# A state-space and mixture-of-experts layer: a second PSUM bank for two expert products, decay of all steps in SBUF

### Which function is being tuned?

```python
# x: 4 x 1024 x 256;  D_INNER 512, D_STATE 16;  32 experts of 256 -> 128 -> 256
def step(h, inp):                       # state space, over time
    dt, bt, ct, xt = inp
    dA = jnp.exp(dt[:, :, None] * A[None])                      # decay
    h = dA * h + dt[:, :, None] * bt[:, None, :] * xt[:, :, None]   # h = decay*h + u
    y = jnp.einsum('bds,bs->bd', h, ct) + D * xt
    return (h, y)

gate = silu(jnp.einsum('th,ehi->eti', x, Wg) + bg[:, None, :])  # experts
up = jnp.einsum('th,ehi->eti', x, Wu) + bu[:, None, :]
down = jnp.einsum('eti,eih->eth', gate * up, Wd) + bd[:, None, :]
routed = jnp.einsum('te,eth->th', w_full, down)                 # w_full: top 8 of 32
```

### What does the change do?

Steps 32 to 127 write their decay to `decay_sb` in SBUF, as the first 32 did, so their scans read decay and u both from SBUF. The two banks p_u then are free once the turned chunks are over: p_u[0] becomes the second bank of gate/up, p_u[1] the second of down. Gate/up and down of a pair now wait for what the pair before last left. The second pair waits once for the scans of the turned steps.

```diff
--- before.py
+++ after.py
@@ -216,6 +216,7 @@
         p_x = bank("p_x")
         p_gu = bank("p_gu")
         p_dn = bank("p_dn")
+        gu_banks, dn_banks = [p_gu, p_u[0]], [p_dn, p_u[1]]
 
 
         row_store = nc.dram_tensor("row_store", [TOKENS, ROW], F32).ap()
@@ -823,14 +824,13 @@
                 if m % (G * NS) == 0:
                     act.wait_ge(S["delta"], c + 1)
                 wait(act, S["scan"], m - 1)
-                target = decay_sb[:, g % 2, :] if turned(c) else p_u[g % 2][:, :]
-                act.activation(target, delta[c % 2][:, g, :], ACT.Exp, scale=a_neg[:, s * G + g:s * G + g + 1])\
+                act.activation(decay_sb[:, g % 2, :], delta[c % 2][:, g, :], ACT.Exp, scale=a_neg[:, s * G + g:s * G + g + 1])\
                    .then_inc(S["decay"], 1)
 
             def gate(q):
                 act.wait_ge(S["gu"], q + 1)
                 wait(act, S["gated"], q - 1)
-                act.activation(gate_tanh[q % 2], p_gu[:, 0:2 * NI], ACT.Tanh, scale=0.5).then_inc(S["gate_tanh"], 1)
+                act.activation(gate_tanh[q % 2], gu_banks[q % 2][:, 0:2 * NI], ACT.Tanh, scale=0.5).then_inc(S["gate_tanh"], 1)
 
             def take_xg(q):
                 act.wait_ge(S["x_turned"], q + 1)
@@ -843,7 +843,7 @@
                 for j in range(2):
                     if q >= 2:
                         act.wait_ge(S_added[j], 16 * (adds_before[2 * q - 4 + j] + 1))
-                    act.activation(y_rows[q % 2][:, j, :], p_dn[:, j * DM:(j + 1) * DM], ACT.Copy,
+                    act.activation(y_rows[q % 2][:, j, :], dn_banks[q % 2][:, j * DM:(j + 1) * DM], ACT.Copy,
                                    scale=w_col[:, q % COL_RING, j:j + 1]).then_inc(S["y_rows"], 1)
 
             for r in range(ROUNDS):
@@ -1175,12 +1175,12 @@
                 dve.wait_ge(S["decay"], G * n + g + 1)
                 if turned(c):
                     dve.wait_ge(S["u"], G * n + g + 1)
-                    decay, u = decay_sb[:, g % 2, :], p_u[g % 2][:, :]
+                    u = p_u[g % 2][:, :]
                 else:
                     m = 2 * n + g // 2
                     if g % 2 == 0:
                         dve.wait_ge(S["uP"], 2 * (n - TURNED_STEPS) + g // 2 + 1)
-                    decay, u = p_u[g % 2][:, :], u_area[:, (m % U_HALVES) * 2 + g % 2, :]
+                    u = u_area[:, (m % U_HALVES) * 2 + g % 2, :]
                 if g == 0 and n >= 2:
                     dve.wait_ge(S["hT"], TT * (n - 1))
                     wait(dve, S["h_kept"], h_kept_before(n - 1))
@@ -1190,7 +1190,7 @@
                     if g == 0:
                         dve.wait_ge(S["h_kept"], h_kept_before((c - 1) * NS + s + 1))
                     initial = h_kept[:, s, g:g + 1]
-                dve.tensor_tensor_scan(h[n % 2][:, g, :], decay, u, initial, ALU.mult, ALU.add).then_inc(S["scan"], 1)
+                dve.tensor_tensor_scan(h[n % 2][:, g, :], decay_sb[:, g % 2, :], u, initial, ALU.mult, ALU.add).then_inc(S["scan"], 1)
 
             def add_y(n, t):
                 c, s = divmod(n, NS)
@@ -1208,11 +1208,11 @@
             def gated_up(q):
                 dve.wait_ge(S["gate_tanh"], q + 1)
                 wait(dve, S["hid"], q)
-                dve.scalar_tensor_tensor(out=gated, in0=gate_tanh[q % 2], scalar=1.0, in1=p_gu[:, 0:2 * NI],
+                dve.scalar_tensor_tensor(out=gated, in0=gate_tanh[q % 2], scalar=1.0, in1=gu_banks[q % 2][:, 0:2 * NI],
                                          op0=ALU.add, op1=ALU.mult).then_inc(S["gated"], 1)
                 dve.wait_ge(S["gated"], q + 1)
                 wait(dve, S["down"], q - 1)
-                dve.tensor_tensor(hid[q % 2], gated, p_gu[:, 2 * NI:4 * NI], ALU.mult).then_inc(S["hid"], 1)
+                dve.tensor_tensor(hid[q % 2], gated, gu_banks[q % 2][:, 2 * NI:4 * NI], ALU.mult).then_inc(S["hid"], 1)
 
             for r in range(ROUNDS):
                 if r < CHUNKS:
@@ -1479,10 +1479,12 @@
             def gate_up(q, j):
                 if j == 0:
                     pe.wait_ge(S["xgT"], q + 1)
-                    wait(pe, S["hid"], q)
+                    wait(pe, S["hid"], q - 1)
+                    if q == 1:
+                        pe.wait_ge(S["scan"], G * TURNED_STEPS)
                     both = expert_of[:, 2 * q:2 * q + 2].rearrange("e (t o) -> e t o", o=1).broadcast_to([2 * NE, 2, P])
                     for i in range(2):
-                        pe.matmul(p_gu[:, i * 2 * NI:(i + 1) * 2 * NI], expert_b[:, i * NI:(i + 1) * NI], both,
+                        pe.matmul(gu_banks[q % 2][:, i * 2 * NI:(i + 1) * 2 * NI], expert_b[:, i * NI:(i + 1) * NI], both,
                                   start=(i == 0), stop=False, skip_group_check=True)
                 tile = 2 * q + j
                 w = w_tile[tile % W_RING]
@@ -1490,7 +1492,7 @@
                 for i in range(2):
                     for k in range(KM):
                         at = (2 * i + k) * NI
-                        mm = pe.matmul(p_gu[:, i * 2 * NI + j * P:i * 2 * NI + (j + 1) * P], w[:, at:at + NI],
+                        mm = pe.matmul(gu_banks[q % 2][:, i * 2 * NI + j * P:i * 2 * NI + (j + 1) * P], w[:, at:at + NI],
                                        xgT[q % 2][:, k, j * P:(j + 1) * P], start=False,
                                        stop=(j == 1 and i == 1 and k == 1), skip_group_check=True)
                 if j == 1:
@@ -1498,9 +1500,9 @@
 
             def down(q):
                 pe.wait_ge(S["hid"], q + 1)
-                wait(pe, S["y_rows"], 2 * q)
+                wait(pe, S["y_rows"], 2 * (q - 1))
                 for j in range(2):
-                    mm = pe.matmul(p_dn[:, j * DM:(j + 1) * DM], hid[q % 2][:, j * P:(j + 1) * P],
+                    mm = pe.matmul(dn_banks[q % 2][:, j * DM:(j + 1) * DM], hid[q % 2][:, j * P:(j + 1) * P],
                                    w_tile[(2 * q + j) % W_RING][:, GU_COLS:W_COLS], start=True, stop=True)
                 mm.then_inc(S["down"], 1)
 
```

### Where does the old version spend its time?

How to read it: one execution, slowest core, us unless ns; L and a number is a source line. 1 busy time by engine, 2 the same in 40 slices (tenths; PEclk the granted TensorE clock), 3 DMA queues, 4 the chain that set the end, 5 groups by cost and what they waited for, 6 DMA issues and landing times.

```text
span 2206.7 us, 28148 instructions
## 1 busy us (share of the span) xinstructions
PE 1581.6 (72%) x8172; PEld 1197.9 (54%) x8172; DVE 1360.5 (62%) x1894; ACT 921.2 (42%) x1698; POOL 1369.3 (62%) x982
## 2 busy tenths in 40 slices
PE   6765774866477768867678767787676876869765
PEld 4433443643345557645566555765556754567554
DVE  4646865886567466565665665665746557566674
ACT  1325754575325344343443434434344344444431
POOL 1114787777675577646766667665666656666681
PEclk9577977988788888988889989798888997879976
DMA  4443332434144557656667666676566765657654
GB/s 169 140 154 136 115 135 98 129 106 137 73 141 104 124 140 172 147 129 155 133 149 156 148 140 150 147 172 142 134 136 143 180 142 125 144 134 171 156 118 86
DMA packets 263557, 303.99 MB, mean 138 GB/s; under 512 B 100701, under 2 KB 203582, under 8 KB 262430
## 3 DMA queue, kind: packets, MB, share of 16 engines
q1 hardware_dynamic: 203230, 213.26, 33.3%
q0 software_dynamic: 60176, 88.94, 21.8%
HBM read 203.36 MB, written 107.25 MB: 141 GB/s over the span
## 4 chain that ended last, share of the span: by engine, by line
PE 31%; issue 16%; POOL 13%; DVE 12%; DMA 6%; ACT 5%; DVEq 0%; POOLq 0%; ACTq 0%; SPq 0%
PE p_gu L1493 9%; POOL u_area L600 6%; DMA out_y<-y_rows,token_of 5%; DVE h L1193 4%; PE p_h L1457 4%; POOL slot_store L548 4%; PE p_dn L1503 3%; PE p_side L1360 3%; DVE y L1205 2%; PE p_side L1351 2%; PE p_gu L1485 2%; PE p_x L1475 2%; DVE scratch L1126 1%; DVE area L1211 1%; PE p_side L1370 1%
## 5 line engine op out<-in xcount | busy, mean ns | idle before, releaser
L1205 DVE SCALAR_TENSOR_TENSOR y<-p_h,bcT,y 128x512 f32<-128x512 f32 x512 | 375.7, 734 | 291.9 <-PE p_h L1457 291.3
L600 POOL TENSOR_TENSOR u_area<-du,chosen_b 128x1024 f32<-128x1024 f32 x192 | 525.4, 2798 | 39.7 <-DVE du L1156 15.4
L576 POOL DMA_INDIRECT out_y<-y_rows,token_of x144 | 237.2, 1647 | 433.8 <-ACT y_rows L846 396.4
L827 ACT ACTIVATE p_u<-delta,a_neg 128x512 f32<-128x512 f32 x384 | 264.4, 689 | 384.5 <-DVE h L1193 383.7
L1457 PE MATMUL p_h<-ident,h 128*128 128x128 f32 x2048 | 334.6, 303 | 87.2 <-DVE h L1193 71.9
L1493 PE MATMUL p_gu<-area 128*128 128x128 f32 x2304 | 388.2, 324 | 0.0
L1493 PEld LDWEIGHTS p_gu<-area 128*128 128x128 f32 x2304 | 349.1, 232 | 34.2 <-issue 20.4
L1457 PEld LDWEIGHTS p_h<-ident,h 128*128 128x128 f32 x2048 | 273.6, 158 | 134.3 <-DVE h L1193 103.0
L548 POOL DMA_INDIRECT slot_store<-row_ring,slot_of x256 | 252.1, 985 | 74.9 <-issue 74.1
L1485 PE MATMUL p_gu<-expert_of,expert_b 64*128 64x256 f32 x288 | 76.5, 350 | 264.4 <-DVE area L1215 263.9
L576 POOL DMA_INDIRECT odd_sum<-y_rows,token_of x144 | 226.9, 1576 | 50.2 <-issue 41.3
(11 more groups left out here) (182 smaller groups left out, 2246.6 us busy)
## 6 DMA issues: line engine op xcount, KB each, us to landing
area<-in_expert_w SPq DMA_DIRECT2D x288, 384.0 KB, 3.3
row_ring<-slot_store SPq DMA_DIRECT2D x144, 256.0 KB, 4.3
chosen_b<-b_store SPq DMA_DIRECT2D x96, 256.0 KB, 4.4
x_row<-row_store SPq DMA_DIRECT2D x8, 580.0 KB, 6.7
slot_store<-spare_row SPq DMA_DIRECT2D x1, 4640.0 KB, 17.4
row_ring<-row_store SPq DMA_DIRECT2D x8, 580.0 KB, 4.9
w_col<-slot_store SPq DMA_DIRECT2D x288, 0.5 KB, 3.2
odd_sum<-spare_row SPq DMA_DIRECT2D x1, 4224.0 KB, 27.8
```

The lines of the kernel that those rows point to most:

```text
L576: pool.indirect_dma_start((io["out"], odd_sum)[j][:, :], bass.IndirectOffsetOnAxis(ap=token_of[:, k, j:j + 1].bitcast(U32), axis=0), y_row ...
L600: pool.tensor_tensor(u_area[:, area_at:area_at + 2, :], du[:, blocks, :], b_all[k].rearrange("p (o t) -> p o t", o=1).broadcast_to([P, 2, T]),
L827: act.activation(target, delta[c % 2][:, g, :], ACT.Exp, scale=a_neg[:, s * G + g:s * G + g + 1])\
L1205: dve.scalar_tensor_tensor(out=tile, in0=p_h[t % 2][:, :], scalar=bcT[c % 2][:, t, NS + s:NS + s + 1], in1=tile, op0=ALU.mult, op1=ALU.add ...
```

### What were the times without the change?

| | |
|---|---|
| time, median of 2 | 2209.09 us (2208.97 to 2209.2) |
| profiled execution | 2208.57 us, span 2206.7 us |
| PE matmul busy | 1581.6 us (72%) |
| VectorE (DVE) busy | 1360.5 us (62%) |
| ScalarE (ACT) busy | 921.2 us (42%) |
| GpSimd (POOL) busy | 1369.3 us (62%) |
| chain that ended last, by engine | PE 31%, issue 16%, POOL 13%, DVE 12%, DMA 6%, ACT 5% |

### What was expected?

No engine was taken as full: PE, ACT and DVE hand work round in a ring. 2209 - 100 (shorter PE waits) + 150 (scan stalls) gave about 2260 us, between 2120 and 2390, with a 0.50 chance of slower.

### Did it help?

Slower: a run takes 2.6% more time than it did.

| | before | after |
|---|---|---|
| time, median | 2209.09 us | 2267.39 us |
| ratio | | 1.0264, 95% interval 1.0218 to 1.031 |
| span of the profiled execution | 2206.7 us | 2263.2 us |
| PE matmul busy | 1581.6 us | 1586.5 us |
| VectorE busy | 1360.5 us | 1655.8 us |

The kernel became 58 us slower. One engine's busy time grew by far more than that: VectorE's, by 295 us, though it does the same instructions. PE's matmuls took only 5 us longer in all, although the clock granted to TensorE (mean over the run) was 0.83 of full speed after and 0.846 before; so slower matmuls do not account for the 58 us.

A forecast was written before the change was run, and what follows sets the result against it.

The forecast's parts named there:

- PE's wait for VectorE's product that frees the gate/up bank goes: Expert pairs: 243.8 us of PE idling in 90 waits goes, but next waits follow; gain some 100 us.
- 0.42 us from a single pair: Gain where PE's weight load first waits for ACT's token copy: 0.42 us in the pair shown, times 43, 18 us.
- a share of two thirds: The other 47 gate/up waits, 127 us: about two thirds, 85 us, is won, since VectorE soon limits.
- scans with two SBUF operands are held up while GpSimd works in SBUF: 384 scans now read both operands from SBUF; VectorE is held up by GpSimd, as read from the convolution's times.
- one to two stalls per step of about 1.3 us: Scans of the 96 steps, delayed by GpSimd's u product: 125 to 250 us of VectorE time.
- some 150 us of the stalls reach the end: Of the VectorE stall time, some 150 us lengthens the kernel, as ACT's decay, gate and token copy stand behind scans.
- way to the other side: Stalls fall into VectorE's idle time or scans don't stall; the 100 us gain stands alone, about 2110 us; faster: chance 0.25.

### Why was the prediction right: 2260 us forecast, 2267 us measured?

**The main cause.** The change took the decay of 384 scans out of PSUM, so they read both operands from SBUF, and 127 of them were held up by GpSimd's work in SBUF, 116 of these by the product that makes u: 295 us more VectorE time, with no instruction more. With the decay alone moved to SBUF and the banks left as they were, the kernel took 2433 us, 224 us above before. The second banks gave 166 us of that back, which leaves the 58 us that were measured.

| | GpSimd's u product whole | u product cut to 8 of 512 columns |
|---|---|---|
| kernel before | 2209.6 us | 2150.9 us |
| changed kernel | 2267.4 us | 2053.5 us |
| the change costs (+) or gives (-) | +58 us | -97 us |

The table shows cause and size: the same change is a gain of 97 us when GpSimd's product is short, and a loss when it is long. The product's length costs the kernel before 59 us and the changed kernel 214 us. The short product takes 274 of the 295 us of hold-up away, and what it saves beyond the kernel before, 155 us, is the price of that hold-up in the changed kernel (what the convolution gains, 23 us in either kernel, drops out). The price beside single banks, 224 us, is that of the whole move of the decay; it was not tried with the short product.

**Forecast: PE's wait for VectorE's product that frees the gate/up bank goes, and the next wait lies just behind it, a gain of some 100 us.** Right. That wait (243.8 us) vanished, and PE then waited 191 us for ACT's copy of the turned tokens. With GpSimd's product short, where the scans lose only 21 us, the change gave 97 us. That it came so near is in part luck: the 100 us were built on 0.42 us from a single pair and on a share of two thirds that no row shows. What the forecast left out is that the gain is not one number: with the scans held up, the banks gave 166 us. With the decay in SBUF and single banks, PE's wait for that product grew from 263.9 to 364.0 us over the whole run; with two banks, 208.6 us of waiting for ACT's copy stood in its place. I read this as the product standing behind the held-up scans in VectorE's order, where PE has to wait for it with one bank and not with two. PE's matmuls also took 75 us less in all with two banks, and no run tells this share of the 166 us from that of the wait.

**Forecast: scans with two SBUF operands are held up while GpSimd works in SBUF.** Right, and the sign of the change hung on it. The sign was to be read in the kernel before, in another instruction: a convolution with a median of 752 ns and a mean of 1097 had two SBUF operands, while the scan with one operand in PSUM never went beyond 1224 ns (1283 with the state carried over). The trace of the kernel before bears the reading out: 28.5 of the convolution's 33 us above its median end within 0.4 us of the end of a u product. After the change the scan showed the same picture: a median of 1216 ns and a mean of 1996. With only the even groups' decay in SBUF, the longest scan of those took 8049 ns, and of the odd groups, with decay in PSUM in the same steps, 1279 ns.

The Trainium skill has this on its page "SBUF — State Buffer", in the section "Who interferes with whom": a VectorE instruction with two SBUF inputs contends with a GpSimd instruction that reads SBUF, and one with at most one such input, outside the two-port modes, doesn't. The runs agree, for the scan too: 127 of 384 held up with two SBUF inputs, none of 384 with one.

**Forecast: one to two stalls per step of about 1.3 us, 125 to 250 us of VectorE time.** The number was right (127 in 96 steps), the length too small: 295 us / 127 = 2.3 us each. The 1.3 us came from a single product laid over a single scan. In the trace 108 scans wait for one product, with a median of 1.9 us, and 19 wait through two or three in a row, 88 us in all; the longest scan took 8.2 us.

**Forecast: some 150 us of the stalls reach the end.** Right in size, 155 us by the table, but out of 274 us (57%), where 150 out of 125 to 250 us had been forecast (80% of the middle). The stalls were longer than forecast and a smaller share of them got through, and that the two errors cancel is luck. So is the closeness of 2260 to 2267 us: with single banks the pieces are 224 us of cost and 166 us of gain, and only their difference is near that of 150 and 100. There more got through, 224 us of time for 261 us of longer scans. I read this as the other engines having less room to run ahead with one bank; it was not tried by itself.

**The forecast's way to the other side: 2110 us, if the stalls fall into idle time or scans don't stall.** It did not come to pass, but its size was about right. The changed kernel with the short product took 2053 us; of its 156 us below before, 59 us are what the short product gives the kernel before too, and the 97 us left stand against the 100 us forecast.

**Whether both banks are needed.** With the second bank for gate/up alone, the odd groups' decay back in PSUM and a single bank for down, the kernel took 2190 us, 0.9% less than before (0.7 to 1.0%). That run changes the bank and half of the scans together, so it doesn't give the worth of the bank for down alone; its waits for rows before down are 14 us.

### What carries over to other kernels?

Before an operand of a VectorE instruction moves from PSUM to SBUF, look at what GpSimd does at that time. The scan with one operand in PSUM and one in SBUF ran unhindered beside GpSimd; with both in SBUF it was held up in a third of its executions. A mean well above the median, with a far maximum, in any instruction of the old kernel that has both in SBUF can tell of this before the change is made; the timeline must then show whether the long ones end with a GpSimd instruction. A freed PSUM bank should be priced together with what took its tenant in: here the two banks were worth 97 us with hardly any hold-up and 166 us with it, and the move beside single banks cost 224 us. Moving half of the decays for one bank left the kernel 19 us faster than before.

### What did the runs show of the hardware?

**A held-up scan can be passed by GpSimd's next product, though it is not always.** Timelines of GpSimd and VectorE in the changed kernel:

```profile
1185.45 1.57 POOL L577 DMA_INDIRECT odd_sum<-y_rows,token_of  x1 [0.30 <-issue]
1186.44 0.79 POOL L607 COPY h_kept<-h 128x4 f32<-128x4 f32 x1
1186.60 2.96 POOL L601 TENSOR_TENSOR u_area<-du,chosen_b 128x1024 f32<-128x1024 f32 x1
1188.90 1.91 POOL L529 DMA_DIRECT2D out_y<-scratch  x1
1189.71 3.48 POOL L601 TENSOR_TENSOR u_area<-du,chosen_b 128x1024 f32<-128x1024 f32 x1
```

```profile
1186.09 8.19 DVE L1193 TENSOR_TENSOR_SCAN h<-decay_sb,u_area 128x512 f32<-128x512 f32 x1
```

The scan starts at 1186.09 us and begins its work only at 1193.07 (its end less 1.21), when the second product ends at 1193.19: two products and a transfer's issue went ahead of it. The starts of GpSimd's spans are rough, so which of them already held the scan at 1186.09 stays open. Of the 127 held-up scans, 19 waited through two or three products, as this one did. In 9 others the scan came first although GpSimd's next product followed within 0.1 us:

```profile
798.90 1.85 POOL L515 TENSOR_TENSOR sp_back<-scratch,sp_back 128x512 f32<-128x512 f32 x1
800.83 2.09 POOL L519 TENSOR_TENSOR delta<-delta,sp_back 128x512 f32<-128x512 f32 x1
```

```profile
798.28 3.56 DVE L1193 TENSOR_TENSOR_SCAN h<-decay_sb,u_area 128x512 f32<-128x512 f32 x1
```

This scan begins its work at 800.63 us, next to the end of the first product at 800.75, and the second product then takes 2.09 us, where the same product took at most 1.35 us in the kernel before:

```profile
L518 POOL TENSOR_TENSOR delta<-delta,sp_back x32: 1255/1264/1348, 137.8 to 1945.8; 128x512 f32<-128x512 f32 x32
```

So GpSimd is held up as well. In all 9 the product that ends is L515 or L519; the 19 were passed after u products (L601) and after L508, a product of the same kind that writes `xs`. What decides between the two is open. The Trainium skill's page "SBUF — State Buffer", section "SBUF: two separate sides", says that whichever of the two starts first gets the shared ports for the whole instruction and the other is blocked. The traces agree that it is blocked, but in those 19 cases the wait went on beyond one GpSimd instruction.

**An indirect transfer's issue did not hold the scan, but came out longer beside it.** The scan at 1243.90 us in the changed kernel lies inside such an issue and takes its undisturbed 1.21 us. Of the 88 scans there that start inside an indirect transfer's issue and overlap no tensor product of GpSimd, none took more than 0.03 us longer than undisturbed:

```profile
1243.65 1.56 POOL L577 DMA_INDIRECT odd_sum<-y_rows,token_of  x1 [0.30 <-DVE h L1193]
```

```profile
1243.90 1.21 DVE L1193 TENSOR_TENSOR_SCAN h<-decay_sb,u_area 128x512 f32<-128x512 f32 x1
```

The other way round, the issues into `out_y` had a mean of 1647 ns in the kernel before and 1648 with the short product, and of 1944 ns in the changed kernel, 1905 with single banks, 1932 with half of the decays in PSUM and 1830 with the short product. In the changed kernel the 122 issues that lie over a two-operand scan had a mean of 1998 ns, the other 22 one of 1646; in the kernel before, 107 lay over a scan with one operand in PSUM and had a mean of 1652. So the issue is longer beside scans with both operands in SBUF. How the scan lengthens it, the runs do not show.
